# Attention scores over 63 and 64 array rows instead of 48 and 49, and products with V over 32 columns instead of 18

## The chip, the cores and the metric

The kernel runs on one core of a Trainium2 chip. The metric is the time of one execution on the device in microseconds (us), taken as the median of several runs. A core has TensorE (PE, whose weight loads are listed apart as PEld), VectorE (DVE), ScalarE (ACT), GpSimd (POOL) and SyncE (SP, which here issues most DMAs).

## The reference, cut to what matters

64 batches of 128 tokens of width 256 pass through one gated cross-attention layer (16 heads of width 16, keys and values from 128 context rows of width 192) and one layer of 32 experts, of which each token uses one:

```python
q = (layernorm(x) @ wq + bq)      # 64 x 16 heads x 128 x 16
k = ctx @ wk + bk
v = ctx @ wv + bv
attn = softmax(q @ k^T / 4)       # 128 x 128 for each batch and head
x = x + tanh(g0) * (attn @ v @ wo + bo)
h = layernorm(x)
e = argmax(h @ router_w^T + router_b)
x = x + tanh(g1) * relu(relu(h @ w1[e] + b1[e]) @ w2[e] + b2[e])
```

## The kernel before

Four batches form a group, and there are 16 groups (GROUPS). The first part, the attention, is a pipeline over the groups: `schedule` calls `step` on every engine with a group number from -4 to 17, and in one step an engine works on different stages of different groups: the first layernorm of group s+4, projections of group s+3, the row maxima of the scores of group s+1, softmax and products with V of group s, routing of groups s-1 and s-2. The order in a step is written out by hand, in 16 chunks of four heads of one batch (CHUNKS, CH). The second part moves the tokens to rows sorted by expert and works through 96 tiles of 128 tokens.

Q and K are kept as a high and a low f16 part. In `qstk` and `kstk` (partitions x 3 buffers x 8 heads x 512 tokens, f16) each head's 16 rows stand three times, one under another: in one of them high, in the others low or high, so that one product over STACK = 48 rows gives high*high + low*high + high*low. The two halves of the partitions (rows from 0 and rows from 64) hold different heads. A 49th row, at row 48 of each half, carries the constant 64 (`ms_row`) in kstk and minus the row maximum over 64 (`mrow`) in qstk. It is used by the second, transposed score product alone, which so gives the scores less their maximum.

In each chunk TensorE makes, in `score_pairs`, four score products S of group s+1 (L1078, 48 rows) and four transposed ones ST of group s (L1084, 49 rows), alternating, each pair on the two halves of the array. VectorE reduces S to maxima (`max_chunk`, L815), ScalarE takes the exponential of ST into `pt` (`exp_chunk`, L643), and two chunks later TensorE multiplies `pt` by V (`times_v`, L1100): in V each head has 18 columns (VW), 16 of values and two of ones that give the sum of the exponentials. The four heads of a chunk write to partitions 0, 32, 64 and 96 on of a bank of AV. These products are in f32, and each takes two matmul records. Partitions 18 to 31 of each quarter are never written after the start, where VectorE has set both AV banks to zero (L780, L781).

At the start SyncE loads weights, biases and the first inputs; GpSimd sets constants, the ones in `v` among them (L489); ScalarE makes high parts of the weights, counted by the semaphore `w_hi`; VectorE makes the low parts (L783 to L798), counted by `w_lo`, and then the statistics of the first group (L802, `x_stats`). TensorE waits for all five `w_lo` ahead of the first step. SyncE writes the constant row with six DMAs (L343) and waits for `row_in` ahead of its first step. Every engine runs its own instructions strictly in the order written.

Of the kernel before, what the change touches and what calls it, by code (L numbers as in the profile page):

```python
# [32 lines left out]
P = 128  # L33
BATCHES, D, DC = 64, 256, 192
HEADS, DH = 16, 16
E, H = 32, 64
GB = 4
# [3 lines left out]
KT = D // P  # L41
HP = HEADS // 2
STACK = 3 * DH
CHUNKS = 16
CH = 4
NPT = 3
LAG = 2
VW = DH + 2
# [43 lines left out]
def wait(eng, sem, value):  # L92

    if isinstance(value, int) and value <= 0:
        return
    eng.wait_ge(sem, value)


def build(nc, x, ctx_t, g2, wq, bq, wk, bk, wv, bv, wo, bo, rw, rb, w1, b1, w2, b2, out):
    es = ExitStack()  # L100
    with es:
        def sb(name, shape, dt=F32):
            return es.enter_context(nc.sbuf_tensor(name, shape, dt))
# [19 lines left out]
        half = sb("half", [P, GB])  # L123
# [39 lines left out]

        qstk = sb("qstk", [P, 3, HP, GT], F16)
        kstk = sb("kstk", [P, 3, HP, GT], F16)
        v = sb("v", [P, 3, GB * HEADS * VW])
        mx = sb("mx", [P, GB, HEADS])
        mrow = sb("mrow", [HEADS, GT], F16)
        pt = sb("pt", [P, NPT, CH * P])
# [66 lines left out]
        S = [pb("S0"), pb("S1")]  # L236
        ST = [pb("ST0"), pb("ST1")]
        AV = [pb("AV0"), pb("AV1")]
        M = [pb("M0"), pb("M1")]

        names = """consts w_in w_in2 w_raw8 w_hi w_lo g_in tanh_done bias_in bv_wide bvwo_ready
        gb_a gb_done row_in pool_set av_set b2_hi b2_lo b2_rows
        ln1_st ln1_mv ln1_sm xn_done y_hi y_t xt_ready xt_hi xt_lo q_ready q_hi q_lo k_ready k_hi k_lo
        v_ready v_done
        s_ready s_max mt_ready m_done st_ready exp_done av_ready av_out o_ready nrm_r nrm_done at_ready
# [5 lines left out]
        s_ = {n: sem(n) for n in names}  # L251
# [58 lines left out]
        def _(sp):  # L310
# [27 lines left out]
            sp.wait_ge(s_["pool_set"], 1)  # L338
            sp.dma_start(rows[PADS:PADS + P, :], pad[:, :]).then_inc(pad_out, 16)

            for buf in range(3):
                for t in range(KT):
                    sp.dma_start(kstk[64 * t + STACK:64 * t + STACK + 1, buf, :, :],  # L343
                                 ms_row[:].unsqueeze(1).to_broadcast([1, HP, GT])).then_inc(s_["row_in"], 16)
            sp.wait_ge(s_["row_in"], 16 * 6)

            def send_max(n1):

                if n1.real():
                    wait(sp, s_["m_done"], n1.count(1, 1))  # L350
                    for half in range(2):
                        sp.dma_start(qstk[64 * half + STACK:64 * half + STACK + 1, n1.tri, :, :],
                                     mrow[HP * half:HP * half + HP, :]).then_inc(m_in[n1.par], 16)

            def step(s):
                a, n1, g = s.plus(3), s.plus(1), s
                if s.off > -4:
                    load_x(s.plus(4))
                if a.real():

                    for t in range(KT):
                        wait(sp, s_["q_hi"], a.count(2, t + 1))
                        sp.dma_start(q_image[a.par, t, 1].rearrange("d j n -> j d n"), qs[:, 0, t, :]
                                     ).then_inc(q_out, 16)
                    for t in range(KT):
                        wait(sp, s_["q_lo"], a.count(2, t + 1))
                        sp.dma_start(q_image[a.par, t, 0].rearrange("d j n -> j d n"), qs[:, 1, t, :]
                                     ).then_inc(q_out, 16)
                    for t in range(KT):
                        wait(sp, s_["k_hi"], a.count(2, t + 1))  # L370
                        sp.dma_start(k_image[a.par, t, 0].rearrange("d j n -> j d n"), ks[:, 0, t, :]
                                     ).then_inc(k_out, 16)
                    for t in range(KT):
                        wait(sp, s_["k_lo"], a.count(2, t + 1))
                        sp.dma_start(k_image[a.par, t, 1].rearrange("d j n -> j d n"), ks[:, 1, t, :]
                                     ).then_inc(k_out, 16)

                    wait(sp, s_["ew_r8"], a.count(2))
                    wait(sp, s_["ew_lo"], a.count(2))
                    sp.dma_start(w1r[:, :], w1[:, a.count(SLICE * KT * H):a.count(SLICE * KT * H, SLICE * KT * H)]).then_inc(ew_in, 16)  # L380
                    sp.dma_start(w2r[:, :], w2[:, a.count(SLICE * D):a.count(SLICE * D, SLICE * D)]).then_inc(ew_in, 16)
                send_max(n1)
                if a.real():

                    def stack(dst, src, first):

                        for t in range(KT):
                            rows_of = 64 * t
                            sp.dma_start(dst[rows_of:rows_of + DH], src[t, first]).then_inc(stk[a.tri], 16)
                            sp.dma_start(dst[rows_of + DH:rows_of + 3 * DH], src[t].rearrange("a d j n -> (a d) j n")  # L390
                                         ).then_inc(stk[a.tri], 16)

                    if g.real():
                        wait(sp, s_["st_ready"], g.count(CHUNKS, CHUNKS))
                    wait(sp, q_out, a.count(64, 64))
                    stack(qstk[:, a.tri, :, :], q_image[a.par], 1)
                    wait(sp, k_out, a.count(64, 64))
                    stack(kstk[:, a.tri, :, :], k_image[a.par], 0)
                if n1.real():

                    wait(sp, s_["x2_done"], n1.count(2))
                    sp.dma_start(xres[:, :, :],
                                 x[n1.count(GB):n1.count(GB, GB), :, :].rearrange("b p n -> p b n")).then_inc(xr_in[n1.par], 16)
# [54 lines left out]
        def _(pool):  # L458
            g_ = nc.gpsimd
# [26 lines left out]
            g_.memset(ms_row[:], MS)  # L486
            for n in range(PACK):
                g_.memset(places[:, :, n:n + 1], float(E ** n))
            g_.memset(v[:], 1.0)  # L489
            g_.memset(x2[:, :, :, D + 3:D + 4], 0.0)  # L490
            g_.memset(pad[:], 0.0).then_inc(s_["consts"], 1)
            pool.wait_ge(s_["consts"], 1)
# [279 lines left out]
        def _(dve):  # L772
            v_ = nc.vector
# [5 lines left out]

            v_.memset(AV[0][:], 0.0)  # L780
            v_.memset(AV[1][:], 0.0).then_inc(s_["av_set"], 1)  # L781
            dve.wait_ge(s_["w_hi"], 2)
            v_.tensor_tensor(wq_s[:, 1, :, :], wraw[:, 0:2, :], wq_s[:, 0, :, :], ALU.subtract).then_inc(s_["w_lo"], 1)  # L783
            v_.tensor_tensor(wk_s[:, 1, :, :], wraw[:, 2:4, :], wk_s[:, 0, :, :], ALU.subtract).then_inc(s_["w_lo"], 1)
            dve.wait_ge(s_["b2_hi"], 2)
            v_.tensor_tensor(b2hl[:, 1, :], b2raw[:], b2hl[:, 0, :], ALU.subtract).then_inc(s_["b2_lo"], 1)
            v_.tensor_tensor(rw_s[:, 1, :, :], rw_raw[:], rw_s[:, 0, :, :], ALU.subtract).then_inc(s_["w_lo"], 1)
# [247 lines left out]
        def _(pe):  # L1035
# [29 lines left out]
            def score_pairs(n1, g, c):  # L1065

                b = c // 4
                tok = slice(b * P, (b + 1) * P)
                cs, ct = c % 4, (c % 4) ^ 2
                if n1.real():  # L1070
                    scores_wait(n1, c)
                if g.real():
                    scores_t_wait(g, c)
                for i in range(CH):
                    cols = slice(i * P, (i + 1) * P)
                    if n1.real():
                        row, hp = 64 * (cs // 2), CH * (cs % 2) + i
                        last = t_.matmul(S[(c + 1) % 2][:, cols], qstk[row:row + STACK, n1.tri, hp, tok],  # L1078
                                         kstk[row:row + STACK, n1.tri, hp, tok], start=True, stop=True)
                        if i == CH - 1:  # L1080
                            last.then_inc(s_["s_ready"], 1)
                    if g.real():
                        row, hp = 64 * (ct // 2), CH * (ct % 2) + i
                        last = t_.matmul(ST[c % 2][:, cols], kstk[row:row + STACK + 1, g.tri, hp, tok],  # L1084
                                         qstk[row:row + STACK + 1, g.tri, hp, tok], start=True, stop=True)
                        if i == CH - 1:
                            last.then_inc(s_["st_ready"], 1)

            def times_v(g, c):

                b, cc = c // 4, (c % 4) ^ 2
                pe.wait_ge(s_["exp_done"], g.count(CHUNKS, c + 1))
                if c % 4 == 0:
                    if b >= 2:
                        pe.wait_ge(s_["av_out"], g.count(4, b - 1))
                    else:
                        wait(pe, s_["nrm_done"], g.count(4))
                for i in range(CH):
                    h = (b * HEADS + CH * cc + i) * VW
                    last = t_.matmul(AV[b % 2][32 * i:32 * i + VW, cc * P:(cc + 1) * P], v[:, g.tri, h:h + VW],  # L1100
                                     pt[:, c % NPT, i * P:(i + 1) * P], start=True, stop=True)
                last.then_inc(s_["av_ready"], 1)

# [264 lines left out]
```

## Time and profile before

| | |
|---|---|
| runs, us | 783.97, 786.76, 790.71 (median 786.76) |
| the profiled execution | 783.9 us, span 782.0 us |
| granted TensorE clock, mean over the span | 0.922 |
| PE busy | 620.5 us (79%), 7430 matmuls |
| PEld busy | 380.0 us |
| DVE busy | 574.1 us (73%) |
| ACT busy | 467.9 us (60%) |
| POOL busy | 460.2 us (59%) |

The span runs from the first to the last instruction. The attention takes the stretch up to about 560 us; the experts' tiles follow up to the end. Busy times of PE overlap from one matmul to the next, since matmuls are pipelined. In the rows below, idle time in brackets is that of the engine ahead of the instruction, with what ended it. L numbers are lines of the kernel.

### The profile page before, as it was taken

Reading aid. Unit: us, or ns where it says so; the run is one execution under the profiler, and the core shown is the slowest. Engines: PE = TensorE matmul, PEld = TensorE weight load, DVE = VectorE, ACT = ScalarE, POOL = GpSimd, SP = SyncE. Lnnn points to the kernel's source line nnn. Section 1 sums busy time; section 2 is a strip of 40 time slices with the busy share of each in tenths; the row PEclk is TensorE's granted clock in tenths of the full one; section 3 lists DMA queues with packets and bytes.
Section 4 is the critical chain, followed back from the end, with each engine's and each line's share of the span. In section 5 each row is a group of like instructions: output and inputs, shape, how many; then the busy total and the mean of one; then the engine's idle time right before and its main releaser. Section 6 shows DMA issues by size and latency. Waiting matters only on the chain.

```text
span 782.0 us, 22770 instructions
## 1 busy us (share of the span) xinstructions
PE 620.5 (79%) x7430; PEld 380.0 (49%) x7430; DVE 574.1 (73%) x1575; ACT 467.9 (60%) x996; POOL 460.2 (59%) x690
## 2 busy tenths in 40 slices
PE   1556889999999999999999998778314688888881
PEld 0233455665665665655655655555312355445540
DVE  3324678888888898898898887776443688888882
ACT  4232467567667667667667666456003588888882
POOL 3455545577767768758768764255421466666664
PEclk9976899999999999999999998999555799998996
DMA  4398677647758748658658645101044444454430
GB/s 129 99 190 190 142 199 198 151 147 196 168 160 194 175 151 198 151 174 200 155 173 204 150 120 123 56 31 58 20 136 158 131 146 132 139 145 130 138 97 0
DMA packets 77867, 110.55 MB, mean 141 GB/s; under 512 B 11559, under 2 KB 64444, under 8 KB 74689
## 3 DMA queue, kind: packets, MB, share of 16 engines
q1 hardware_dynamic: 70080, 92.23, 47.1%
q0 software_dynamic: 7680, 16.93, 6.4%
q8 instruction: 64, 1.05, 0.6%
q14 instruction: 43, 0.34, 0.2%
HBM read 70.68 MB, written 42.27 MB: 144 GB/s over the span
## 4 chain that ended last, share of the span: by engine, by line
PE 42%; issue 18%; DVE 16%; POOL 12%; ACT 6%; DMA 2%; SPq 1%; POOLq 1%; ACTq 0%; DVEq 0%
PE M L1177 11%; POOL out L590 8%; PE S L1078 7%; PE AV L1100 7%; PE M L1266 6%; DVE mx L815 5%; DVE xt L844 4%; DVE ot L922 3%; PE ST L1177 3%; POOL carry_p L463 2%; PE S L1205 2%; DMA w2r<-w 2%; ACT pt L643 2%; DVE st L886 2%; PE S L1249 1%
## 5 line engine op out<-in xcount | busy, mean ns | idle before, releaser
L815 DVE TENSOR_REDUCE mx<-S 128x4 f32<-128x512 f32 x256 | 170.7, 683 | 26.5 <-PE S L1078 24.6
L643 ACT ACTIVATE pt<-ST 128x512 f32<-128x512 f32 x256 | 150.3, 603 | 33.0 <-PE ST L1084 32.0
L1078 PE MATMUL S<-kstk,qstk 48*128 48x128 f16 x1024 | 102.7, 223 | 17.1 <-DVE mx L815 14.9
L1100 PE MATMUL AV<-pt,v 128*18 128x128 f32 x2048 | 104.6, 282 | 5.6 <-ACT pt L643 5.6
L1084 PE MATMUL ST<-qstk,kstk 49*128 49x128 f16 x1024 | 102.1, 221 | 0.5 <-ACT pt L643 0.5
L1078 PEld LDWEIGHTS S<-kstk,qstk 48*128 48x128 f16 x1024 | 58.7, 96 | 82.0 <-issue 47.6
L463 POOL TENSOR_TENSOR carry_p<-zero_e 128x1 f32<-128x1 f32 x97 | 23.0, 237 | 110.5 <-DVE posi L837 56.4
L1177 PE MATMUL ST<-qs,w1s 128*128 128x128 f16 x576 | 67.2, 235 | 9.7 <-issue 5.1
L569 POOL DMA_INDIRECT expert_rows<-x,posi x64 | 63.3, 989 | 17.2 <-issue 17.2
L744 ACT CAST qs<-S 128x256 f16<-128x256 f32 x96 | 35.7, 371 | 58.2 <-PE S L1290 56.8
L1290 PE MATMUL S<-ident,yin 128*128 128x128 f32 x192 | 41.1, 299 | 32.9 <-DVE yin L1002 23.7
L1177 PEld LDWEIGHTS ST<-qs,w1s 128*128 x576 | 42.5, 101 | 39.5 <-issue 31.8
L844 DVE TENSOR_TENSOR xt<-M,xt 128x512 f16<-128x512 f32 x64 | 43.3, 678 | 22.6 <-ACT xt L676 17.7
L590 POOL DMA_INDIRECT out<-xin,posn x48 | 48.9, 1019 | 18.4 <-issue 18.4
L1084 PEld LDWEIGHTS ST<-qstk,kstk 49*128 49x128 f16 x1024 | 57.8, 95 | 3.4 <-issue 1.7
L590 POOL DMA_INDIRECT out<-xn,posn x48 | 48.7, 1015 | 17.3 <-issue 17.1
L1002 DVE TENSOR_SCALAR yin<-x 128x256 f32<-128x256 f32 x96 | 40.5, 422 | 24.2 <-DMA x<-expert_rows 24.1
L1177 PE MATMUL M<-xt,wq_s 128*128 128x512 f16 x192 | 52.2, 415 | 7.4 <-DVE xt L844 7.4
L1266 PE MATMUL M<-wo_s,xt 128*128 128x256 f16 x384 | 46.0, 278 | 10.9 <-DVE xt L844 10.9
L1100 PEld LDWEIGHTS AV<-pt,v 128*18 128x18 f32 x2048 | 35.9, 96 | 34.1 <-ACT pt L643 10.1
L721 ACT CAST xt<-S 128x512 f16<-128x512 f32 x32 | 17.2, 589 | 53.9 <-PE S L1249 53.9
L681 ACT ACTIVATE qs<-M,bqk 128x512 f16<-128x512 f32 x32 | 22.0, 687 | 44.9 <-PE M L1177 44.9
(182 smaller groups left out, 1498.6 us busy)
## 6 DMA issues: line engine op xcount, KB each, us to landing
x<-expert_rows SPq DMA_DIRECT2D x96, 130.0 KB, 2.1
xin<-x SPq DMA_DIRECT2D x16, 512.0 KB, 7.8
yin<-ctx_t SPq DMA_DIRECT2D x16, 512.0 KB, 7.6
q_image<-qs SPq DMA_DIRECT2D x64, 128.0 KB
k_image<-ks SPq DMA_DIRECT2D x64, 128.0 KB
qstk<-q_image SPq DMA_DIRECT2D x32, 256.0 KB, 5.3
kstk<-k_image SPq DMA_DIRECT2D x32, 256.0 KB, 7.5
xres<-x SPq DMA_DIRECT2D x16, 512.0 KB, 6.6
```

Of the source, the lines that this page charges most:

```text
L569: g_.indirect_dma_start(out=rows[:, :], out_offset=bass.IndirectOffsetOnAxis(ap=posi[:, b:b + 1], axis=0), in_=x2[:, r.par, b, :], in_offs ...
L590: g_.indirect_dma_start(out=out, out_offset=bass.IndirectOffsetOnAxis(ap=ido[:, m:m + 1], axis=0), in_=yo[m], in_offset=None, bounds_check ...
L643: a_.activation(pt[:, c % NPT, :], ST[c % 2][:], ACT.Exp, scale=0.25 / (WS * WS)).then_inc(s_["exp_done"], 1)
L815: v_.reduce_max(mx[:, b, CH * cc:CH * cc + CH], S[(c + 1) % 2][:].rearrange("p (h t) -> p h t", h=CH), X).then_inc(s_["s_max"], 1)
L844: v_.tensor_tensor(dst, src, hi, ALU.subtract).then_inc(s_[done], 1)
L1002: v_.tensor_scalar(gn[:, n % 2, :], gt[:, n, 0:D], gt[:, n, D:D + 1], gt[:, n, D + 1:D + 2], ALU.mult, ALU.add).then_inc(s_["f_norm"], 1)
L1078: last = t_.matmul(S[(c + 1) % 2][:, cols], qstk[row:row + STACK, n1.tri, hp, tok], kstk[row:row + STACK, n1.tri, hp, tok], start=True, st ...
L1084: last = t_.matmul(ST[c % 2][:, cols], kstk[row:row + STACK + 1, g.tri, hp, tok], qstk[row:row + STACK + 1, g.tri, hp, tok], start=True, s ...
L1100: last = t_.matmul(AV[b % 2][32 * i:32 * i + VW, cc * P:(cc + 1) * P], v[:, g.tri, h:h + VW], pt[:, c % NPT, i * P:(i + 1) * P], start=Tru ...
L1177: last = t_.matmul(bank, w, m, start=(n == 0), stop=(n == len(pairs) - 1))
L1266: last = t_.matmul(M[b // 2][:, (b % 2) * D:(b % 2) * D + D], at[:, i, t, tok], wo_s[:, j, t, :], start=(t == 0 and n == 0 and b % 2 == 0) ...
L1290: last = t_.transpose(S[n % 2][:, k * P:(k + 1) * P], gn[:, n % 2, k * P:(k + 1) * P], ident[:])
```

## The change

The shared row with the maximum moves from row 48 to row 63 of each half (TOP = 63), and the rows between, 48 to 62, are zeros in both stacks. S is taken over 63 rows and ST over 64. The products with V take 32 columns of V: the head's own 18 and the first 14 of the next head's, which land in partitions of AV that nobody uses. The tile of V gets 14 columns more at its end for that.

Four memsets on VectorE write the zeros, over partitions 32 to 63 and 96 to 127 of all three buffers of kstk, and then of qstk: 3 x 8 x 512 = 12,288 f16 elements for each partition and memset. The two of kstk stand ahead of the low parts of wq and wk, the two of qstk behind them. SyncE waits for the first two ahead of its six row DMAs, and for all four ahead of each group's copies into the stacks.

```diff
+TOP = 63
...
-        v = sb("v", [P, 3, GB * HEADS * VW])
+        v_all = sb("v", [P, 3 * GB * HEADS * VW + 32 - VW])
+        v = v_all[:, 0:3 * GB * HEADS * VW].rearrange("p (a n) -> p a n", a=3)
...
+            sp.wait_ge(s_["stk_zero"], 2)
             for buf in range(3):
                 for t in range(KT):
-                    sp.dma_start(kstk[64 * t + STACK:64 * t + STACK + 1, buf, :, :],
+                    sp.dma_start(kstk[64 * t + TOP:64 * t + TOP + 1, buf, :, :],
                                  ms_row[:].unsqueeze(1).to_broadcast([1, HP, GT])).then_inc(s_["row_in"], 16)
...
-                        sp.dma_start(qstk[64 * half + STACK:64 * half + STACK + 1, n1.tri, :, :],
+                        sp.dma_start(qstk[64 * half + TOP:64 * half + TOP + 1, n1.tri, :, :],
...
                         wait(sp, s_["st_ready"], g.count(CHUNKS, CHUNKS))
+                    sp.wait_ge(s_["stk_zero"], 4)
...
-            g_.memset(v[:], 1.0)
+            g_.memset(v_all[:], 1.0)
...
             v_.memset(AV[0][:], 0.0)
             v_.memset(AV[1][:], 0.0).then_inc(s_["av_set"], 1)
+            for t in range(2):
+                v_.memset(kstk[64 * t + 32:64 * t + 64, :, :, :], 0.0).then_inc(s_["stk_zero"], 1)
             dve.wait_ge(s_["w_hi"], 2)
             v_.tensor_tensor(wq_s[:, 1, :, :], wraw[:, 0:2, :], wq_s[:, 0, :, :], ALU.subtract).then_inc(s_["w_lo"], 1)
             v_.tensor_tensor(wk_s[:, 1, :, :], wraw[:, 2:4, :], wk_s[:, 0, :, :], ALU.subtract).then_inc(s_["w_lo"], 1)
+            for t in range(2):
+                v_.memset(qstk[64 * t + 32:64 * t + 64, :, :, :], 0.0).then_inc(s_["stk_zero"], 1)
...
-                        last = t_.matmul(S[(c + 1) % 2][:, cols], qstk[row:row + STACK, n1.tri, hp, tok],
-                                         kstk[row:row + STACK, n1.tri, hp, tok], start=True, stop=True)
+                        last = t_.matmul(S[(c + 1) % 2][:, cols], qstk[row:row + TOP, n1.tri, hp, tok],
+                                         kstk[row:row + TOP, n1.tri, hp, tok], start=True, stop=True)
...
-                        last = t_.matmul(ST[c % 2][:, cols], kstk[row:row + STACK + 1, g.tri, hp, tok],
-                                         qstk[row:row + STACK + 1, g.tri, hp, tok], start=True, stop=True)
+                        last = t_.matmul(ST[c % 2][:, cols], kstk[row:row + TOP + 1, g.tri, hp, tok],
+                                         qstk[row:row + TOP + 1, g.tri, hp, tok], start=True, stop=True)
...
-                    h = (b * HEADS + CH * cc + i) * VW
-                    last = t_.matmul(AV[b % 2][32 * i:32 * i + VW, cc * P:(cc + 1) * P], v[:, g.tri, h:h + VW],
+                    h = ((g.tri * GB + b) * HEADS + CH * cc + i) * VW
+                    last = t_.matmul(AV[b % 2][32 * i:32 * i + 32, cc * P:(cc + 1) * P], v_all[:, h:h + 32],
                                      pt[:, c % NPT, i * P:(i + 1) * P], start=True, stop=True)
```

## Rows read from the trace of the kernel before

**Rows 1.** The page: granted TensorE clock (PEclk) in 40 slices of 19.55 us.

```profile
PEclk9976899999999999999999998999555799998996
```

**Rows 2.** Busy time by stretch; columns PE, PEld, DVE, ACT, POOL, granted clock, DMA, GB/s.

```profile
13.21:18.33 5.12, 2.04 (x4) 1.17 (x4) 2.62 (x7) 3.48 (x7) 0.00 (x0) 1.00 0.02 4
354.00:383.70 29.70, 27.77 (x400) 17.51 (x399) 25.60 (x67) 19.75 (x38) 21.38 (x33) 1.00 0.68 175
472.70:500.30 27.60, 23.23 (x348) 14.38 (x349) 20.14 (x52) 16.68 (x31) 13.10 (x19) 0.81 0.38 81
500.30:525.60 25.30, 19.64 (x348) 12.91 (x349) 20.94 (x52) 13.95 (x25) 10.84 (x17) 1.00 0.13 44
481.90:492.10 10.20, 10.17 (x140) 4.94 (x136) 7.59 (x21) 5.90 (x11) 6.70 (x12) 0.50 0.01 2
```

**Rows 3.** PE in one chunk of a full step: start, busy us, engine, line, operation.

```profile
365.06 0.41 PE L1100 MATMUL AV<-pt,v 128*18 128x128 f32 x8
365.41 0.23 PE L1078 MATMUL S<-kstk,qstk 48*128 48x128 f16 x1
...
365.74 0.41 PE L1100 MATMUL AV<-pt,v 128*18 128x128 f32 x8
```

**Rows 4.** The page's groups: busy us, mean ns of one, idle before it.

```profile
L815 DVE TENSOR_REDUCE mx<-S 128x4 f32<-128x512 f32 x256 | 170.7, 683 | 26.5 <-PE S L1078 24.6
...
L1100 PE MATMUL AV<-pt,v 128*18 128x128 f32 x2048 | 104.6, 282 | 5.6 <-ACT pt L643 5.6
...
L1078 PEld LDWEIGHTS S<-kstk,qstk 48*128 48x128 f16 x1024 | 58.7, 96 | 82.0 <-issue 47.6
...
L1177 PEld LDWEIGHTS ST<-qs,w1s 128*128 x576 | 42.5, 101 | 39.5 <-issue 31.8
```

**Rows 5.** VectorE in order of time, from the start to the first statistics.

```profile
0.96 0.48 DVE L780 MEMSET AV<- 128x512 f32 x1 [0.96 <-PEq L1362]
1.50 0.48 DVE L781 MEMSET AV<- 128x512 f32 x1
11.93 0.69 DVE L783 TENSOR_TENSOR wq_s<-xn,wq_s 128x512 f16<-128x512 f32 x1 [9.94 <-ACT wk_s L617]
...
13.21 0.41 DVE L786 TENSOR_TENSOR b2hl<-ot,b2hl 32x256 f16<-32x256 f32 x1
...
17.72 0.69 DVE L798 TENSOR_TENSOR wo_s<-xres,wo_s 128x512 f16<-128x512 f32 x1 [1.25 <-ACT wo_s L637]
18.33 1.40 DVE L802 BATCH_NORM_STATS2 st<-xin 128x6 f32<-128x256 f32 x4
```

**Rows 6.** GpSimd's memsets at the start, in order of time.

```profile
2.71 0.51 POOL L486 MEMSET ms_row<- 1x512 f16 x1
...
3.42 2.97 POOL L489 MEMSET v<- 128x3456 f32 x1
```

**Rows 7.** The other engines around VectorE's first statistics, in order of time.

```profile
9.04 4.23 SPq L343 DMA_DIRECT2D kstk<-ms_row  x6
...
20.36 0.20 POOL L504 TENSOR_TENSOR ve<-mv,eps_c 128x4 f32<-128x4 f32 x1 [12.87 <-DVE mv L808]
...
24.81 1.94 PE L1124 MATMUL M<-ident,xn 128*128 128x128 f32 x8 [9.19 <-POOL xn L578]
...
25.93 0.58 ACT L676 CAST xt<-M 128x512 f16<-128x512 f32 x1 [8.24 <-PE M L1124]
```

**Rows 8.** Single lines of one step, 354 to 383.7 us: duration ns min/median/max.

```profile
L1100 PEld LDWEIGHTS AV<-pt,v x128: 93/97/99, 358.8 to 376.1; 128*18 128x18 f32 x128
L1100 PE MATMUL AV<-pt,v x128: 272/273/287, 358.8 to 376.2; 128*18 128x128 f32 x128
...
L1152 PE MATMUL M<-ident,xn x8: 272/272/330, 372.2 to 374.6; 128*128 128x128 f32 x8
...
L1205 PEld LDWEIGHTS S<-ident,ot x8: 140/141/143, 377.9 to 378.6; 128*128 128x128 f32 x8
...
L1111 PEld LDWEIGHTS M<-ident,mx x4: 90/90/91, 377.4 to 377.8; 128*16 128x16 f32 x4
```

More of the change, by code:

```diff
@@ L241, in build @@
         names = """consts w_in w_in2 w_raw8 w_hi w_lo g_in tanh_done bias_in bv_wide bvwo_ready
-        gb_a gb_done row_in pool_set av_set b2_hi b2_lo b2_rows
+        gb_a gb_done row_in pool_set av_set stk_zero b2_hi b2_lo b2_rows
         ln1_st ln1_mv ln1_sm xn_done y_hi y_t xt_ready xt_hi xt_lo q_ready q_hi q_lo k_ready k_hi k_lo
```

## The prediction

> **What bounds the kernel now.** I read the views in this order. The page's line of the granted clock first [rows 1]: the attention's long middle, slices 6 to 24, shows 9 throughout (0.9 or more), and the low slices lie in the ramp at the start (slices 3 to 5), in one slice near 485 us, and behind the attention. Then the busy times by stretch [rows 2]: in a full step of 29.7 us PE is busy 27.77 us and DVE 25.60, so both are nearly full and PE is the tighter one. Third, PE in one chunk [rows 3]: from one burst of products with V to the next are 0.68 us, of which the V burst takes 0.35 (365.06 to 365.41) and the eight score products 0.33 (365.41 to 365.74). VectorE's reduction of one chunk takes 683 ns [rows 4]. So the bare chunk is a tie between the two engines, and whatever lengthens PE's burst goes nearly whole into the time. Last, the start [rows 5, 7]: this is one chain of single steps. VectorE finishes the low parts of the weights, takes the statistics of the first group at 18.33, GpSimd waits 12.87 us for those, PE waits 9.19 us for GpSimd, ScalarE waits 8.24 us for PE. Nothing of the pipeline runs beside it, so a delay of the statistics is a delay of everything. The change touches two places: that chain, with four memsets, and PE's chunk, with more rows and columns.
>
> **Part 1: the four memsets (decides the result).** The trace has no f16 memset on VectorE and none of this size. The nearest rows are VectorE's own two memsets of 128x512 f32 [rows 5]: they start at 0.96 and 1.50, so 512 elements take 0.54 us, 1.055 ns each. Each new one has 12,288 elements per partition, and partitions cost nothing, as all work side by side: 12,288 x 1.055 ns = 12.96 us. I take that value because it is the same engine and instruction. That the type is f16 might make it faster; the one f16 memset in the rows, on GpSimd, takes 0.51 us for 512, which is 1.0 ns each, against 0.86 ns each for the f32 one (2.97 us for 3,456) [rows 6], so on that engine two-byte elements gain nothing. Bounds: 0.86 ns each (10.6 us for one) inside the forecast; a half or a quarter of 12.96, if two or four elements go at a time, as rivals.
>
> The Trainium skill speaks to the same point ("VectorE: DVE Perf Modes", section "Zero memsets can be issued as uint32 (trn2)"): a memset takes one cycle for each element whatever its type, which agrees with the 1.055 ns of [rows 5], and a zero memset of two-byte elements can be issued over half as many four-byte ones. By the first half of this rule the sum is the one below; by the second, if the build did that by itself, it would be the rival called B.
>
> Now the chain on VectorE, engine in order. The two AV memsets end at 1.50 + 0.54 = 2.04. The two of kstk run 2.04 + 2 x 12.96 = 27.96. The wait for `w_hi` (met at 11.93 before [rows 5]) is long over. Low parts of wq and wk: 13.21 - 11.93 = 1.28, so 29.24. The two of qstk: 55.16. Then what VectorE does from 13.21 to 18.33: 5.12 us, of which it is busy 2.62 [rows 2]; the rest is waiting for ScalarE and PE, which by then are done, so 2.62 counts: 57.78. The statistics began at 18.33, so everything behind them moves by 39.45 us. In general, with M for one memset, the delay is 4M - 12.4 us; below M = 4.95 the first two hide in the 9.94 us that VectorE idled for ScalarE [rows 5], and it is 2M - 2.5.
>
> What is queued behind and who waits: TensorE for the five `w_lo` (it then waits for GpSimd's normalised input anyway, at 24.81 + 39.45), and SyncE for `stk_zero`, at 27.96 instead of going at 9.04; its six row DMAs take 4.23 us to issue [rows 7] and end near 32, when the next thing on its queue, the second group's input, would wait for GpSimd until about 64. So that wait costs nothing, with some 30 us of cover; with that cover gone it would cost the 4.23. The second wait of SyncE is met at 55.16, ahead of the first stack copies. Loads made before 18 us finish earlier relative to their use, which gains nothing, as no one waited for them at the end of the chain.
>
> GpSimd's memset of v grows by 14 elements, 14 x 0.86 ns = 12 ns, ahead of 12.87 us of idling: nothing. Copies that send the row maximum go to another row of the same size: nothing.
>
> **Part 2: 32 columns of V.** Each chunk has eight weight loads and eight matmuls for V, 2,048 matmuls in 256 bursts [rows 3, 4]. The moving side stays 128 columns wide. A load of 16 columns in f32 takes 90 ns, of 128 columns 141 (medians) [rows 8]: 51 ns for 112 columns, 0.455 each, so 14 more columns are 6.4 ns. Is a load exposed? The longest matmul of the V product takes 287 ns against 272 at least, that of the 128-column f32 transposes 330 against 272 [rows 8]. I read the excess as the first load of a burst, which hides behind nothing: 15 ns at 18 columns, 58 at 128, 0.39 each, 5.5 for 14 more. The rest hides behind the stream. I take 6 ns x 256 = 1.5 us, all on PE's path, as PE is the fuller engine. Bounds: nothing, where DVE's 683 ns ends last; and all eight loads one after another, 8 x 6.4 x 256 = 13 us, as a rival.
>
> The Trainium skill has loads at their columns divided by 1.2 in ns ("TensorE: Matmul & The Clock Gate", section "LDWEIGHTS (loading the stationary operand)"). An estimate by that page would be 12 ns for the 14 columns and 3.0 us for the 256 bursts, where the slope in [rows 8] gives half of it.
>
> **Part 3: 63 and 64 rows.** The moving columns stay 128, and so does the count. Loads over 48 rows take 96 ns, over 128 rows 101 [rows 4]: 5 ns for 80 rows, 1 ns for 15. They are pulled ahead of the stream between matmuls, so I take nothing; the upper bound is 8 x 1 ns x 256 = 2 us.
>
> **Part 4: the clock.** The one way in which the change can gain is a higher granted clock, if more active rows and columns keep it up. In the middle nothing is to be had. From 481.9 to 492.1 it is at 0.50 (1.2 GHz), in the first step without projections for a later group, though PE is busy for 10.17 of the 10.2 us; that step takes 27.6 us and the next, with the same 348 matmuls, 25.3 [rows 2]. So holding the clock there is worth up to 2.3 us. In the ramp PE mostly waits for others, and behind the attention the change adds nothing. I take nothing, since neither the drop nor its absence elsewhere is tied to rows by any row here, and keep -2.3 as the bound.
>
> **Sum.** 783.9 (profiled execution; span 782.0 and 1.9 around it) + 39.45 + 1.5 = 824.9. The median of the runs shown, 786.8, lies 2.9 above the profiled one, so the forecast for the median is 827.7 us, 5.2% slower.
>
> **The rivals.**
> A, the forecast, one element at a time: 827.7. Its own range goes from 814.5 (0.86 ns each gives M = 10.6 and a delay of 30.0; clock -2.3; no cost for columns) to 834 (the 2 us of part 3 and runs as far above the median as the highest one, 3.9).
> B, two elements at a time: M = 6.48, delay 13.5, 786.8 + 13.5 + 1.5 = 801.8. For it: it is two bytes and zero. Against: [rows 6] show no gain of f16 over f32 elsewhere.
> C, the one that ends on the other side, not slower by 1%: the memsets go four at a time, M = 3.24. The first two are then done at 8.5, inside VectorE's idle time up to 11.93, and only the other two count, 2 x 3.24 - 2.5 = 4.0, so 792.3, or 790 with the clock held. It decides below M = 4.4 us, 0.36 ns an element, where 2M - 2.5 + 1.5 falls under 7.9 us. For it: VectorE idles 9.94 us right there. Against: it needs three times the rate of [rows 5].
> D, the eight loads of a V burst are exposed each: 11.6 us more, 839.3. Against: all eight matmuls of a burst end within 0.41 us [rows 3] while one alone takes 0.28, so they overlap almost wholly.
>
> **How the numbers follow.** A 0.79, B 0.10, C 0.05, D 0.06. To leave no more than 2 in 10 out, the range takes in A and B: 800 to 834 us. What a measurement of this kernel can tell from no change is about 1%, 7.9 us. Slower by more: A, B, D, less a little of B, 0.94. Within 1%: C, 0.05. Faster: 0.01, for a clock gain that no row shows on top of C.
>
> **What would show it.** Four memset rows on VectorE, near 13 us each, between 2 and 55 us (their starts tell more than their busy time); statistics L802 near 57.8 instead of 18.33, and from there on the same steps, 29.7 us each. In full steps V loads near 103 instead of 97 ns, burst 0.35 to 0.36 us, scores unchanged at 0.33. A clock line that is the old one moved two slices to the right. I am wrong if the memset rows start 6.5 or 3.2 us apart, if something that waited at the start for another engine takes back part of the 39 us, if the full step differs from 29.7 by more than 0.3 us, or if the clock's low stretches near the end of the attention go.

## The result, and the profile after

The median went from 786.8 us to 801.81 us (798.14 to 808.07). The ratio is 1.0194, with a 95% interval of 1.0164 to 1.0224: slower by 1.9%, where 5.2% were forecast, and close to what rival B of the prediction gave (801.8). The profiled execution has a span of 797.1 us, 15.1 more than before.

VectorE at the start, changed kernel, in order of time (start, busy us, engine, line, operation; compare [rows 5]):

```profile
1.50 0.48 DVE L785 MEMSET AV<- 128x512 f32 x1
3.32 5.18 DVE L787 MEMSET kstk<- 32x6144 uint32 x1 [1.33 <-issue]
9.84 5.18 DVE L787 MEMSET kstk<- 32x6144 uint32 x1 [1.34 <-issue]
15.04 0.69 DVE L789 TENSOR_TENSOR wq_s<-xn,wq_s 128x512 f16<-128x512 f32 x1
...
17.67 5.18 DVE L792 MEMSET qstk<- 32x6144 uint32 x1 [1.33 <-issue]
24.18 5.18 DVE L792 MEMSET qstk<- 32x6144 uint32 x1 [1.34 <-issue]
29.39 0.41 DVE L794 TENSOR_TENSOR b2hl<-ot,b2hl 32x256 f16<-32x256 f32 x1
...
31.78 1.40 DVE L810 BATCH_NORM_STATS2 st<-xin 128x6 f32<-128x256 f32 x4
```

The reader should look at the shape first. The kernel asks for 12,288 f16 elements, the row says 6,144 of uint32. From one start to the next are 6.51 or 6.52 us, so 1.06 ns an element, the rate of [rows 5], over half as many elements. The busy time alone (5.18) would mislead: the 1.33 us marked as issue belong to the memset. The statistics begin at 31.78 instead of 18.33, 13.45 us later.

The waits of SyncE cost nothing. Its row DMAs go at 15.04, and the next thing on its queue at 38.20 (24.76 before, so 13.44 later, just as late as the statistics):

```profile
15.04 4.23 SPq L346 DMA_DIRECT2D kstk<-ms_row  x6
38.20 0.39 SPq L322 DMA_DIRECT2D xin<-x  x1
```

The loads and products of one step, 368.15 to 397.96 us (duration ns min/median/max; compare [rows 8]), and those of S in 370 to 400:

```profile
L1108 PEld LDWEIGHTS AV<-pt,v x128: 105/109/111, 373.1 to 390.5; 128*32 128x32 f32 x128
L1108 PE MATMUL AV<-pt,v x128: 272/273/298, 373.1 to 390.6; 128*32 128x128 f32 x128
```

```profile
L1086 PEld LDWEIGHTS S<-kstk,qstk x64: 92/94/97, 370.9 to 389.3; 63*128 63x128 f16 x64
```

A load of V has a median of 109 ns instead of 97, and the longest product takes 298 instead of 287; the loads over 63 rows take what those over 48 did (94 here; their mean over the run 96 before, 95 after).

PE in one chunk of that step (compare [rows 3]). From the start of the V burst to that of the next scores are 0.36 us, 0.35 before, and from burst to burst 0.69, 0.68 before:

```profile
379.35 0.43 PE L1108 MATMUL AV<-pt,v 128*32 128x128 f32 x8
379.71 0.23 PE L1086 MATMUL S<-kstk,qstk 63*128 63x128 f16 x1
...
380.04 0.42 PE L1108 MATMUL AV<-pt,v 128*32 128x128 f32 x8
```

The output projection (L1266 before, L1274 after) starts once in each step and so marks its length. In the chain of work that ended last of the kernel before:

```profile
116.21 2.78 PE M L1266 x24
...
472.72 2.78 PE M L1266 x24
...
500.32 2.78 PE M L1266 x24
...
525.61 2.78 PE M L1266 x24
...
546.98 3.67 PE M L1266 x18
```

and of the changed kernel:

```profile
129.79 2.78 PE M L1274 x24
...
487.38 2.78 PE M L1274 x24
512.68 2.78 PE M L1274 x24
...
537.98 4.34 PE M L1274 x24
561.02 2.14 PE M L1274 x18
```

The 15.1 us, mark by mark: 13.45 up to the statistics; 0.13 from there to the first mark (13.58 in all); 1.08 in the twelve full steps to the next mark (357.59 us against 356.51, so 29.80 a step against 29.71); -2.30 in the first late step, the one behind the last full step (25.30 against 27.60); 0.01 in the second; 1.67 in the last (23.04 against 21.37); and 1.06 behind it.

This split is that of two executions. The kernel before, executed once more without an edit (before_again below), had its statistics at 18.05 and reached the first mark at 119.70, 3.49 us later than in the trace above:

```profile
18.05 1.40 DVE L802 BATCH_NORM_STATS2 st<-xin 128x6 f32<-128x256 f32 x4
...
119.70 2.78 PE M L1266 x24
```

From the statistics to the first mark are 97.9 us in one and 101.7 in the other, so a term of 0.13 there is smaller than what one kernel varies by. The start up to the statistics and the length of a full step repeat from trace to trace; the rest of the split does so only in part.

Busy time by stretch, changed kernel, in the three late steps (columns as in [rows 2]):

```profile
487.40:512.70 25.30, 19.81 (x349) 13.24 (x350) 20.93 (x52) 16.50 (x31) 13.11 (x19) 1.00 0.41 87
512.70:538.00 25.30, 19.82 (x349) 13.25 (x350) 20.93 (x52) 13.97 (x25) 10.84 (x17) 1.00 0.13 44
538.00:561.00 23.00, 20.25 (x280) 13.62 (x281) 11.66 (x36) 13.04 (x24) 10.76 (x17) 0.93 0.15 50
```

The first late step had a granted clock of 0.81 before [rows 2] and has 1.00 now; the last has 0.93, where the drop came later before.

### The profile page after: what moved, and what is told of

It reads as the page before. It is cut to its first block, busy times and chain, and to the rows that moved or that the text cites. A ratio compares the mean times of both kernels' runs of the same rounds, so it can differ in the third digit from the quotient of the medians.

```text
span 797.1 us, 22777 instructions
## 1 busy us (share of the span) xinstructions
PE 622.5 (78%) x7430; PEld 387.5 (49%) x7430; DVE 594.9 (75%) x1579; ACT 468.8 (59%) x996; POOL 459.6 (58%) x690
## 3 DMA queue, kind: packets, MB, share of 16 engines
q8 instruction: 64, 1.05, 0.6%
## 4 chain that ended last, share of the span: by engine, by line
PE 40%; DVE 20%; issue 19%; POOL 12%; ACT 5%; DMA 2%; POOLq 1%; SPq 0%; ACTq 0%; DVEq 0%
PE M L1185 11%; POOL out L594 8%; PE AV L1108 7%; PE S L1086 6%; PE M L1274 6%; DVE mx L823 6%; DVE xt L852 4%; DVE ot L930 3%; PE ST L1185 2%; POOL carry_p L467 2%; PE S L1213 2%; DVE st L894 2%; DMA w2r<-w 2%; PE S L1257 1%; DVE qstk L792 1%
## 5 line engine op out<-in xcount | busy, mean ns | idle before, releaser
L1086 PE MATMUL S<-kstk,qstk 63*128 63x128 f16 x1024 | 101.2, 221 | 18.2 <-DVE mx L823 15.4
L1108 PE MATMUL AV<-pt,v 128*32 128x128 f32 x2048 | 106.2, 285 | 5.1 <-ACT pt L647 4.8
L1092 PE MATMUL ST<-qstk,kstk 64*128 64x128 f16 x1024 | 100.9, 220 | 0.5 <-ACT pt L647 0.5
L1086 PEld LDWEIGHTS S<-kstk,qstk 63*128 63x128 f16 x1024 | 57.8, 95 | 80.6 <-issue 46.2
L1298 PE MATMUL S<-ident,yin 128*128 128x128 f32 x192 | 43.2, 312 | 31.5 <-DVE yin L1010 23.7
L1185 PEld LDWEIGHTS ST<-qs,w1s 128*128 x576 | 44.7, 105 | 36.9 <-issue 29.0
L1092 PEld LDWEIGHTS ST<-qstk,kstk 64*128 64x128 f16 x1024 | 57.1, 94 | 3.2 <-issue 1.8
L1108 PEld LDWEIGHTS AV<-pt,v 128*32 128x32 f32 x2048 | 41.5, 108 | 32.9 <-ACT pt L647 9.4
L1274 PE MATMUL M<-wo_s,xt 128*128 128x256 f16 x384 | 46.1, 278 | 10.9 <-DVE xt L852 10.9
L1132 PE MATMUL M<-ident,xn 128*128 128x128 f32 x128 | 23.3, 315 | 35.0 <-POOL xn L582 35.0
L508 POOL TENSOR_TENSOR ve<-mv,eps_c 128x4 f32<-128x4 f32 x32 | 6.5, 204 | 76.0 <-DVE mv L816 75.8
```

The costliest lines, as they stand in the source:

```text
L1086: last = t_.matmul(S[(c + 1) % 2][:, cols], qstk[row:row + TOP, n1.tri, hp, tok], kstk[row:row + TOP, n1.tri, hp, tok], start=True, stop=True)
L1092: last = t_.matmul(ST[c % 2][:, cols], kstk[row:row + TOP + 1, g.tri, hp, tok], qstk[row:row + TOP + 1, g.tri, hp, tok], start=True, stop= ...
L1108: last = t_.matmul(AV[b % 2][32 * i:32 * i + 32, cc * P:(cc + 1) * P], v_all[:, h:h + 32], pt[:, c % NPT, i * P:(i + 1) * P], start=True, ...
L1185: last = t_.matmul(bank, w, m, start=(n == 0), stop=(n == len(pairs) - 1))
L1274: last = t_.matmul(M[b // 2][:, (b % 2) * D:(b % 2) * D + D], at[:, i, t, tok], wo_s[:, j, t, :], start=(t == 0 and n == 0 and b % 2 == 0) ...
L1298: last = t_.transpose(S[n % 2][:, k * P:(k + 1) * P], gn[:, n % 2, k * P:(k + 1) * P], ident[:])
```

## The experiments

Three questions were open: whether the start is the whole cost, whether it is because they are zeros that two f16 elements go at a time, and which part of the change does what to the steps and the clock. Ratios are to the kernel before, with the 95% interval.

**memsets_only.** The start of the change, without the wider scores and products.

```diff
-TOP = 63
+TOP = STACK
...
-    kstk[row:row + TOP + 1, g.tri, hp, tok]      # ST
+    kstk[row:row + STACK + 1, g.tri, hp, tok]
...
-    AV[b % 2][32 * i:32 * i + 32, ...], v_all[:, h:h + 32]
+    AV[b % 2][32 * i:32 * i + VW, ...], v_all[:, h:h + VW]
```

> The four zero memsets and the waits for them stay; the scores take 48 and 49 rows and the products with V 18 columns, as in the kernel before. Theory (the start alone makes the time): the first statistics at 31.8 us instead of 18.3, a full step of 29.71 us as before, about 800.3 us, ratio 1.017. Rival (rows and columns make a good part of the time): clearly less than half of the 15 us remains.

Measured: 800.85 us, ratio 1.0153 (1.0107 to 1.0199). The statistics start at 31.79, the full step is back at 29.70. So the memsets carry nearly all of the change's cost.

```profile
31.79 1.40 DVE L810 BATCH_NORM_STATS2 st<-xin 128x6 f32<-128x256 f32 x4
```

**fill_one.** The same instruction on the same tile, with another value. The rows of qstk opposite stay zero, so the products are the same.

```diff
-                v_.memset(kstk[64 * t + 32:64 * t + 64, :, :, :], 0.0)
+                v_.memset(kstk[64 * t + 32:64 * t + 64, :, :, :], 1.0)
```

> The changed kernel with the two memsets of kstk writing 1.0 instead of 0.0 (the rows of qstk opposite stay zero, so the products are the same). Theory (only a memset of zeros is turned into one of half as many four-byte elements, and one element goes per cycle): these two appear as 12,288 f16 elements, start to start 13.0 us instead of 6.5, statistics at 44.8 us, about 814.8 us, ratio 1.036. Rival (two-byte elements go two at a time in any case): 6.5 us each, 801.8 us.

Measured: 813.18 us, ratio 1.0315 (1.0251 to 1.0378). VectorE at the start of fill_one:

```profile
4.60 10.30 DVE L787 MEMSET kstk<- 32x12288 f16 x1 [2.61 <-issue]
17.52 10.30 DVE L787 MEMSET kstk<- 32x12288 f16 x1 [2.62 <-issue]
...
30.47 5.18 DVE L792 MEMSET qstk<- 32x6144 uint32 x1 [1.33 <-issue]
...
44.59 1.40 DVE L810 BATCH_NORM_STATS2 st<-xin 128x6 f32<-128x256 f32 x4
```

With ones the instruction stays f16 over 12,288 elements and takes 12.92 us from start to start, 1.05 ns each. The forecast's 12.96 us is the time of this instruction; the kernel's zeros became another one. The rival falls.

**zeros_gpsimd.** The zeros of qstk go to GpSimd, which idled from 7.5 to 20.4 us.

```diff
-                    sp.wait_ge(s_["stk_zero"], 4)
+                    sp.wait_ge(s_["q_zero"], 2)
...
+            for t in range(2):
+                g_.memset(qstk[64 * t + 32:64 * t + 64, :, :, :].bitcast(U32), 0).then_inc(s_["q_zero"], 1)
+                pool.wait_ge(s_["q_zero"], t + 1)
...
-            for t in range(2):
-                v_.memset(qstk[64 * t + 32:64 * t + 64, :, :, :], 0.0).then_inc(s_["stk_zero"], 1)
```

> The changed kernel with the zeros of qstk written by GpSimd behind its constants, as 6,144 four-byte elements; those of kstk stay on VectorE. Theory (the cost is only VectorE's time ahead of the statistics): GpSimd needs about 5.3 us each and ends near 18.1, ahead of its first use; VectorE reaches the statistics at 18.9, so 0.6 us at the start and 1.5 in the steps: 788.9 us, ratio 1.003. Rival (something else in the change costs time, a wait of SyncE or of the first group): 795 us or more with the statistics at 18.9.

Measured: 787.36 us, ratio 1.0024 (0.9996 to 1.0052). GpSimd, then VectorE:

```profile
7.56 10.48 POOL L506 MEMSET qstk<- 32x6144 uint32 x2
20.73 0.20 POOL L512 TENSOR_TENSOR ve<-mv,eps_c 128x4 f32<-128x4 f32 x1 [2.69 <-DVE mv L818]
```

```profile
9.84 5.18 DVE L791 MEMSET kstk<- 32x6144 uint32 x1 [1.34 <-issue]
15.05 0.69 DVE L793 TENSOR_TENSOR wq_s<-xn,wq_s 128x512 f16<-128x512 f32 x1
...
18.71 1.39 DVE L812 BATCH_NORM_STATS2 st<-xin 128x6 f32<-128x256 f32 x4
```

All the zeros are still written, 0.38 us of their 13.45 are left on the path, and the time is that of before within the interval. The two memsets of kstk fit mostly into time in which VectorE idled: the low part of wq starts at 15.05 instead of 11.93, and from there to the statistics are 3.66 us instead of 6.40, as the waits in between have gone. One thing was not expected: the second step takes 30.14 us instead of 29.77 in this kernel, and 30.03 to 30.04 instead of 29.68 in the three others in which GpSimd writes the zeros of qstk (rows_hidden, rows_hidden_2, st64_s48). In the kernels with all four memsets on VectorE it doesn't happen. The cause is not shown.

**v32_only** and **v24.** The kernel before with 32, or 24, columns of V and the longer tile of V that this needs, and nothing else.

```diff
-                    h = (b * HEADS + CH * cc + i) * VW
-                    last = t_.matmul(AV[b % 2][32 * i:32 * i + VW, ...], v[:, g.tri, h:h + VW],
+                    h = ((g.tri * GB + b) * HEADS + CH * cc + i) * VW
+                    last = t_.matmul(AV[b % 2][32 * i:32 * i + 32, ...], v_all[:, h:h + 32],   # v24: 24 for 32
```

> The kernel before with products with V over 32 columns alone, no memsets, 48 and 49 rows. Theory (the wider loads of V make the full step longer by 0.09 us): step of 29.80 us instead of 29.71, statistics at 18.3, about 788.3 us, ratio 1.002. Rival (the rows make the step longer): step of 29.71, ratio 1.000.

> The kernel before with 24 columns of V instead of 18, nothing else. Theory (the step grows with the columns loaded): a load of V at 97 + 5 = 102 ns and a full step of 29.75 us, between 29.71 at 18 and 29.80 at 32. Rival (it is a matter of a full quarter of the array or not): 29.71 or 29.80.

Measured: v32_only 790.71 us, ratio 1.0063 (1.0029 to 1.0098), full step 29.80; v24 787.18 in one run, full step 29.75. The loads in v24:

```profile
L1101 PEld LDWEIGHTS AV<-pt,v x128: 98/102/104, 361.1 to 378.5; 128*24 128x24 f32 x128
L1101 PE MATMUL AV<-pt,v x128: 272/273/292, 361.1 to 378.6; 128*24 128x128 f32 x128
```

So the columns lengthen the full step and the rows do not. The load goes 97, 102, 109 ns at 18, 24, 32 columns: 0.86 ns a column, and the step 29.71, 29.75, 29.80. The rival of a full quarter falls. The ratio of v32_only lies above the expected 1.002 even at its lower end. The trace shows 0.94 us of the excess in the late steps (75.21 us together against 74.27), but it can't show the rest: it is of one of the shortest of the ten executions (786.43 us, mean granted clock 0.927), while the ten had a mean clock of 0.911, against 0.919 in the nineteen of the kernel before beside them. So the rest may be a lower clock in the other executions; why it should be lower is not shown. The second late step of v32_only, with 32 columns:

```profile
500.40:527.20 26.80, 21.27 (x348) 14.03 (x349) 20.97 (x52) 13.96 (x25) 10.84 (x17) 0.94 0.12 41
```

**before_again.** A second trace of the clock of the kernel before, without an edit.

> The kernel before, unchanged, for a second look at its clock. Theory (with 18 columns it falls in one of the two steps behind the last full one): steps of 27.6 and 25.3 us, or together 51 to 56, not 50.6. Rival (chance): 25.3 and 25.3.

Measured: 788.45 us in one run. The late steps took 27.99 and 25.30 us:

```profile
476.20:504.20 28.00, 24.43 (x349) 15.04 (x350) 20.17 (x52) 16.66 (x31) 13.10 (x19) 0.76 0.37 80
```

**rows_hidden.** The kernel zeros_gpsimd with 18 columns of V again: 63 and 64 rows alone, with the zeros mostly off the path.

```diff
-    AV[b % 2][32 * i:32 * i + 32, ...], v_all[:, h:h + 32]
+    AV[b % 2][32 * i:32 * i + VW, ...], v_all[:, h:h + VW]
```

> Scores over 63 and 64 rows with products with V still over 18 columns; the zeros of qstk are written by GpSimd, those of kstk by VectorE. Theory (rows cost nothing, the columns make the 0.09 us): full step of 29.71 us, statistics at 18.7, about 787.3 us, ratio 1.001. For the clock: if the columns of V alone hold it up in the step behind the last full one, it falls there again and that step takes 26.7 to 27.6 us instead of 25.3; if the rows do it as well, 25.3.

Measured: 785.43 us, ratio 0.9986 (0.9955 to 1.0017), full steps of 29.71 us but for the second. The clock did not fall in either of the two late steps:

```profile
472.90:498.20 25.30, 19.62 (x348) 12.89 (x348) 20.95 (x52) 16.55 (x31) 13.11 (x19) 1.00 0.44 89
498.20:523.50 25.30, 19.62 (x348) 12.90 (x348) 20.95 (x52) 13.96 (x25) 10.84 (x17) 1.00 0.13 44
```

**wide_late.** By then I believed that the columns of V hold the clock, and widened them only where it had fallen.

```diff
+                    w = 32 if 12 <= g.off <= 14 else VW
...
-    AV[b % 2][32 * i:32 * i + 32, ...], v_all[:, h:h + 32]
+    AV[b % 2][32 * i:32 * i + w, ...], v_all[:, h:h + w]
```

> The kernel before with 32 columns of V in groups 12 to 14 alone, where the projections thin out and the clock fell, and 18 in all others. Theory (the columns hold the clock up there): the eleven full steps of groups 1 to 11 at 29.71, those two behind the last full step at 25.3 each instead of 27.6 and 25.3, and no later loss in the last: about 785 us, ratio 0.997. Rival (the clock there falls by chance and not by what the array does): no difference from the kernel before on average, ratio 1.000.

Measured: 790.52 us, ratio 1.0038 (1.0005 to 1.0071). Both late steps were slow, 28.64 and 29.43 us:

```profile
475.60:504.20 28.60, 24.66 (x348) 15.74 (x348) 20.11 (x52) 16.80 (x31) 13.09 (x19) 0.76 0.37 79
504.20:533.70 29.50, 25.04 (x348) 16.40 (x349) 20.15 (x52) 14.27 (x25) 10.82 (x17) 0.77 0.11 38
```

The theory that the columns hold the clock falls, and with rows_hidden beside it the rows are left.

**rows_hidden_2.** The same kernel as rows_hidden, no edit, with more runs.

> The kernel rows_hidden once more (63 and 64 rows, 18 columns, zeros of qstk on GpSimd), for more runs and a second look at its clock. Theory (the rows hold the clock in the two steps behind the last full one): steps of 25.3 and 25.3 us again, then one of 23.0; on average some 2.5 us less there than with 48 rows, less 0.4 at the start: ratio 0.997. Rival (the four looks with 63 rows had luck): 51 us or more for the two steps, ratio 1.000.

Measured: 783.87 us, ratio 0.9953 (0.9935 to 0.9971). The two steps took 25.3 us each again:

```profile
472.90:498.20 25.30, 19.60 (x350) 12.88 (x348) 20.94 (x52) 16.08 (x30) 13.14 (x19) 1.00 0.41 85
498.20:523.50 25.30, 19.61 (x350) 12.88 (x349) 20.95 (x52) 13.95 (x25) 10.88 (x17) 1.00 0.13 44
```

In this set the kernel is faster than the one before by 0.5%, and its twelve executions had a mean granted clock of 0.928, against 0.914 in the seventeen of the kernel before. In the first set the interval still held 1, and the clocks were 0.922 and 0.916. zeros_gpsimd, with the same rows and 32 columns, had no higher mean clock than the kernel before (0.917 and 0.919), so the gain is shown for 63 and 64 rows with 18 columns alone, and there in one set of two.

**st64_s48.** As rows_hidden, with S over 48 rows and only ST over 64.

```diff
-    qstk[row:row + TOP, n1.tri, hp, tok], kstk[row:row + TOP, n1.tri, hp, tok]       # S
+    qstk[row:row + STACK, n1.tri, hp, tok], kstk[row:row + STACK, n1.tri, hp, tok]
```

> As rows_hidden, but the scores S over 48 rows; only the transposed ones take 64. Theory (both products count, and half of the added rows is too little or just enough): between the two, one of the two late steps above 25.3. Rival (the transposed product on 64 rows is enough): 25.3 and 25.3.

Measured: 788.28 us in one run, late steps of 25.32 and 26.95 us:

```profile
501.00:527.90 26.90, 22.30 (x348) 14.14 (x348) 20.75 (x52) 13.86 (x25) 10.87 (x17) 0.87 0.12 41
```

One trace speaks against the rival, that ST alone is enough; it can't say more.

The two late steps and the last one, over all twelve traces (us, from the marks; sums can differ by 0.01 from rounding):

| kernel | rows of S, ST | columns of V | late steps | last | together |
|---|---|---|---|---|---|
| before | 48, 49 | 18 | 27.60, 25.30 | 21.37 | 74.27 |
| before_again | 48, 49 | 18 | 27.99, 25.30 | 21.36 | 74.65 |
| memsets_only | 48, 49 | 18 | 26.73, 29.22 | 21.36 | 77.31 |
| v24 | 48, 49 | 24 | 25.30, 29.23 | 21.42 | 75.95 |
| v32_only | 48, 49 | 32 | 25.31, 26.76 | 23.14 | 75.21 |
| wide_late | 48, 49 | 18 and 32 | 28.64, 29.43 | 21.36 | 79.43 |
| st64_s48 | 48, 64 | 18 | 25.32, 26.95 | 21.36 | 73.63 |
| after | 63, 64 | 32 | 25.30, 25.30 | 23.05 | 73.65 |
| fill_one | 63, 64 | 32 | 25.30, 25.30 | 23.12 | 73.72 |
| zeros_gpsimd | 63, 64 | 32 | 25.31, 25.30 | 23.00 | 73.61 |
| rows_hidden | 63, 64 | 18 | 25.30, 25.30 | 23.03 | 73.63 |
| rows_hidden_2 | 63, 64 | 18 | 25.33, 25.32 | 23.02 | 73.67 |

With S over 48 rows at least one of the two late steps was slow in seven traces of seven, with 63 in none of five. With 63 rows the last step is slower in exchange, as the drop comes there (23.0 to 23.1 us against 21.4; with 48 rows only v32_only has this too, beside its slow late step).

## Why the prediction was wrong, point by point

**The failed step** is the size of one memset in part 1, "12,288 x 1.055 ns = 12.96 us". The rate in it was right (1.06 ns measured), the number of elements was not: a memset of f16 zeros became one of 6,144 four-byte elements and took 6.51 us. fill_one shows both halves, as 1.0 in place of 0.0 gives back 12,288 elements and 12.92 us. The reason for choosing the wrong end was weak: GpSimd's f16 memset in [rows 6] writes 64, not zero, so it could say nothing on a rewriting of zeros. The one memset of two-byte zeros in that trace would have misled too. It is GpSimd's, and it kept its type and its count:

```profile
1.56 0.19 POOL L476 MEMSET hots<- 128x128 bf16 x1
```

The Trainium skill's section "Zero memsets can be issued as uint32 (trn2)" of "VectorE: DVE Perf Modes" names just this form; the rows here agree with it in the rate and in the halving, and B should have had more than 0.10.

**The chain around it held.** With M = 6.51 the prediction's 4M - 12.4 gives 13.6 us, measured 13.45. For fill_one the same chain with two of 12.92 and two of 6.51 gives 26.5, measured 26.26 (44.59 - 18.33). The delay of the statistics reached the first mark (13.58 us), as expected where no engine has work beside it; that this agrees to 0.13 is luck, as the stretch up to that mark varied by 3.8 us between two executions of the kernel before. The times say it less sharply: memsets_only is 14.6 us slower than the kernel before beside it. SyncE's waits, GpSimd's longer memset of v and the DMAs cost nothing, as forecast.

**The columns of V.** Forecast were 6.4 ns more for a load and 1.5 us in all, 0.09 to 0.10 us for a full step. The step grew by 0.09 us, but the load by 12 ns. The slope drawn between loads of 16 and 128 columns was half the one measured from 18 to 32, and the assumption that all of it counts was off the other way: 16 bursts of 12 ns would be 0.19 us a step. So the right total is luck. Of the sixteen stretches of a full step, cut at the starts of the V bursts, eleven grow by 10 to 14 ns, two stay, and three shrink by 12 to 20 ns, which fits waits of PE for other engines that get shorter there; which engine it was in each is not shown. The place of the exposed load was misread as well. The first four products of a burst, one for each quarter of AV, start 6 to 7 ns apart, and so do the last four; between the fourth and the fifth start lie 102 ns with 18 columns and 114 with 32. One load's length out of eight shows, and it stands in the middle of the burst and not ahead of it. The Trainium skill's rule ("TensorE: Matmul & The Clock Gate", section "LDWEIGHTS (loading the stationary operand)"), columns over 1.2, gives an estimate of 12 ns for the 14 columns, and the trace agrees with its 109 against 97. For the 112 columns between the two loads of [rows 8] the same rule would give 93 ns, where they differ by 51, so there the measurement decides. Rival D, all eight loads exposed, did not happen.

**The rows** cost no time that a row shows: loads of 94 ns in the changed step, full steps of 29.70 with 48 rows (memsets_only) and 29.71 with 63 (rows_hidden).

**The clock** was put at nothing with a bound of -2.3 us. The first late step gained just these 2.30, but the last lost 1.67. Against the other traces with 48 rows the three steps together are 0.6 to 5.8 us shorter with 63 and 64; st64_s48 is as short as they are (73.63). So the term should not have been zero, and the traces tie it to the rows of S, not to the columns. That the clock stays up in the two late steps with 63 rows is what the seven and the five traces show together; why is not shown, and neither is that it holds elsewhere in the kernel.

**The sum.** With 6.51 for one memset the same prediction gives 786.8 + 13.6 + 1.5 = 801.9, against 801.81 measured. The small terms of the two traces (-2.3, 1.67, 1.06) nearly cancel, so that agreement is better than the working deserves.

## What to carry to other kernels

Price a memset by the elements in the instruction that is built, not in the source: its value can change its type. Where the start is one chain, a one-time job costs its full length there and next to nothing on an engine that idles at that time: two of the four memsets moved to GpSimd, the other two fitted into VectorE's own idle time, and 13.45 us became 0.38. When a change bundles two edits, run each alone: the rows with 18 columns gained 0.5% in one set of runs and nothing clear in another, while the columns only cost. And before a split between two traces is read to tenths of a microsecond, take a second trace of the same kernel.

## What the hardware showed unexpectedly

The memset's own row is short. Its busy time is 5.18 us for 6,144 elements where the next instruction can only start after 6.51, and 10.30 where it is 12.92; the missing part stands ahead of it as idle time with no releaser. GpSimd wrote 6,144 four-byte elements in 5.2 us, 0.85 ns each, faster than VectorE's 1.06. With rows of zeros in the array a full step took 29.71 us, without them 29.70, and with them the granted clock stayed at 1.00 through two steps in which it had fallen to 0.50 for some 3 to 14 us at a time.
